# The long filter of layer 1: taps on TensorE as 32x32 tiles instead of 128x128 diagonals

**Trace summary.** The page is one execution under the profiler, slowest core; times in us unless marked ns, Lnnn a source line. Parts: engine busy times, 40 slices in busy tenths (PEclk is TensorE's granted clock), DMA queues, the critical chain, the costliest instruction groups (busy, mean ns, idle before and its releaser), DMA issues. The chain is left out here.

```text
span 4003.6 us, 62476 instructions
## 1 busy us (share of the span) xinstructions
PE 2690.6 (67%) x20718; PEld 1663.2 (42%) x20718; DVE 2183.5 (55%) x4792; ACT 1219.4 (30%) x2351; POOL 1040.7 (26%) x1029
## 2 busy tenths in 40 slices
PE   5999925434230789244837999998834293899993
PEld 3665524322230734113523444444522173676662
DVE  5555564355746289854257666661254596112565
ACT  4444401223200100122422555554423321343332
POOL 0000004100164210023413555552414670000231
PEclk9999957666555889677966999999966596799997
DMA  5100011100033000001220000001220000030112
GB/s 203 47 1 0 1 48 19 32 0 3 0 66 61 1 0 0 0 4 57 61 72 7 9 9 9 9 9 54 59 58 27 16 0 2 11 137 5 36 46 77
DMA packets 145053, 125.82 MB, mean 31 GB/s; under 512 B 55730, under 2 KB 123049, under 8 KB 144092
## 3 DMA queue, kind: packets, MB, share of 16 engines
q1 hardware_dynamic: 128956, 95.69, 8.3%
q0 software_dynamic: 15904, 27.70, 2.3%
HBM read 71.30 MB, written 53.65 MB: 31 GB/s over the span
## 5 line engine op out<-in xcount | busy, mean ns | idle before, releaser
L2533 DVE CUSTOM_DVE_ANT_0 decayed_sd<-decayed_ring,decayed_decay 128x512 f32<-128x512 f32 x512 | 332.0, 689 | 184.1 <-PE decayed_ring L2390 184.1
L441 POOL DMA_INDIRECT rows_out<-experts_y,experts_tok x217 | 211.7, 976 | 649.8 <-DVE experts_y L535 449.4
L2515 ACT ACTIVATE decayed_pt<-decayed_ring 128x512 f32<-128x512 f32 x512 | 278.1, 595 | 242.2 <-PE decayed_ring L2410 242.2
L2390 PE MATMUL decayed_ring<-decayed_k,decayed_q_own 32*128 32x512 f32 x1024 | 289.8, 669 | 2.9 <-ACT decayed_k L2494 2.9
L1928 PE MATMUL fir_ps<-fir_padded,fir_diag 128*128 128x512 f32 x480 | 208.0, 596 | 25.0 <-POOL fir_diag L1902 25.0
L2337 POOL TENSOR_TENSOR decayed_near<-decayed_sd,decayed_top 128x512 f32<-128x512 f32 x128 | 133.8, 1046 | 272.6 <-DVE decayed_top L2533 272.6
L516 DVE TENSOR_TENSOR experts_h<-experts_up,experts_g 128x256 f32<-128x256 f32 x142 | 60.3, 425 | 233.1 <-ACT experts_g L501 233.1
L200 PE MATMUL norm_turned<-all_ident,norm_xn 128*128 128x128 f32 x128 | 35.7, 434 | 217.9 <-DVE norm_xn L138 217.9
L1951 DVE SCALAR_TENSOR_TENSOR fir_acc<-fir_padded,fir_wl,fir_acc 128x512 f32<-128x512 f32 x248 | 168.2, 752 | 0.0
L2422 PE MATMUL decayed_av<-decayed_pt,decayed_v 128*32 128x256 f32 x2048 | 163.8, 392 | 0.5 <-ACT decayed_pt L2515 0.5
L690 PEld LDWEIGHTS moe_down<-moe_w,moe_h 128*128 128x128 f32 x1024 | 131.7, 192 | 56.3 <-issue 55.4
(11 more groups left out here) (552 smaller groups left out, 6595.4 us busy)
## 6 DMA issues: line engine op xcount, KB each, us to landing
rows_in<-linear_zero SPq DMA_DIRECT2D x55, 264.0 KB, 3.7
experts_tok<-rows_in SPq DMA_DIRECT2D x217, 66.0 KB, 1.8
L3w_w<-in_L_experts SPq DMA_DIRECT2D x1, 6912.0 KB, 20.8
L3w_up_bias<-bias_rows SPq DMA_DIRECT2D x1, 4608.0 KB, 31.2
L0s_w<-in_L_experts SPq DMA_DIRECT2D x1, 4112.0 KB, 12.8
L1c_rows<-rows_out SPq DMA_DIRECT2D x16, 256.0 KB, 5.1
L2c_rows<-rows_out SPq DMA_DIRECT2D x16, 256.0 KB, 5.3
L3c_rows<-rows_out SPq DMA_DIRECT2D x16, 256.0 KB, 5.3
```

What stands on the lines that cost most here:

```text
L441: pool.indirect_dma_start(m.rows_out, bass.IndirectOffsetOnAxis(tok[:, q, P:P + 1].bitcast(U32), 0), y[:, q, :], None, bounds_check=2 * NT ...
L2390: pe.matmul(bank("score", 4 * x + g)[:, :], q_own[rows, n % 2, j, qt * P:(qt + 1) * P], k[rows, n % 2, :], start=True, stop=True).then_inc ...
L2515: act.activation(pt[:, y % 2, i, :], bank("far", 4 * y + i)[:, :], ACT.Exp).then_inc(exp_ready, 1)
L2533: dve.tensor_tensor_reduce(out=sd[:, x % 2, g, :], in0=bank("score", 4 * x + g)[:, :], in1=decay[:, qt, :], scale=1.0, scalar=-3.0e38, op0 ...
```

**Timings so far.**

| | us |
|---|---|
| median of 3 runs | 4009.29 |
| lowest and highest run | 4005.13, 4013.74 |
| profiled execution | 4005.39 |
| its span | 4003.6 |

**Computes.**

```python
def causal_dwconv(x, w):
    k = w.shape[-1]
    xc = jnp.pad(jnp.transpose(x, (0, 2, 1)), ((0, 0), (0, 0), (k - 1, 0)))
    y = jax.lax.conv_general_dilated(xc, w[:, None, :], (1,), 'VALID', feature_group_count=w.shape[0], dimension_numbers=('NCH', 'OIH', 'NCH'))
    return jnp.transpose(y, (0, 2, 1))
...
vf = v.reshape(b, l, NH * DV)
fir_short = causal_dwconv(vf, fir_short_w.reshape(NH * DV, FIR_S)).reshape(b, l, NH, DV)
fir_long = causal_dwconv(vf, fir_long_w.reshape(NH * DV, FIR_L)).reshape(b, l, NH, DV)
gate_in = jnp.concatenate([x, branch_stats(fir_short), branch_stats(fir_long), branch_stats(delta_out), branch_stats(v)], -1)
```

**Modification.** The long filter is rebuilt (line numbers in this section are those of the changed kernel). 48 of its 63 taps go to TensorE instead of 30. A diagonal matrix is zero outside its four 32x32 blocks on the diagonal, so a tap is four matmuls of 32x32 tiles, one for each group of 32 channels, and the array has places for sixteen of them. Taps fall in four classes, a = tap modulo 4. Class a uses the input with its channel groups rotated by a: row group i holds channel group (i + a) mod 4, and the tile writes to that group's partitions in a bank of its own. So four consecutive taps use sixteen different tiles and four banks.

- SyncE loads the taps in four rotations (eight transfers instead of two), and makes the three rotated copies of each block's input with six transfers (lines 1906 and 1907); a block's copies wait until TensorE is done with the block two before.
- GpSimd makes the 48 tiles' diagonals in four broadcast products (line 1915).
- TensorE has 192 matmuls a block (line 1939). It waits for ScalarE's copy, the six transfers, and VectorE's sum of the block two before.
- VectorE keeps 15 long and 3 short taps; the last short step and the last addition write to the result buffers, without copies. It adds four banks one after another (line 1986). All transpositions are made per block: the input two blocks ahead (line 1953), the short result (line 1980) and the long result (line 1991).
- All loops are written out.

The diff, with the removed lines cut where the listing above has them:

```diff
@@ -1866,103 +1866,130 @@
...
-    ON_PE = 30
...
+    SHORT, LONG, G = 3, 63, 4
+    ON_PE = 48
+    LEAD = LONG - 1
     with Scope(nc, phase) as s:
...
+        wl = s.sb("wl", [P, G, LONG])
         ws = s.sb("ws", [P, SHORT])
-        diag = s.sb("diag", [P, ON_PE, P])
-        padded = s.sb("padded", [P, 2, LONG - 1 + 512])
+        unit = s.sb("unit", [P, 32])
+        diag = s.sb("diag", [P, ON_PE, 32])
+        padded = s.sb("padded", [P, G, 2, LEAD + 512])
         acc = s.sb("acc", [P, 3, 512])
-        ps = s.banks("ps", 2)
...
+        ps = [s.banks(f"ps{k}_", G) for k in range(2)]
+        loaded, unit_ready, diag_ready, preset, turned, in_ready, ps_ready, summed, tap_done, fir_done = map(
+            s.sem, ("loaded", "unit_ready", "diag_ready", "preset", "turned", "in_ready", "ps_ready", "summed", "tap_done", "fir_done"))
+        rotated = [s.sem(f"rotated{k}") for k in range(2)]
         block = s.enter_context(nc.Block())
...
+        cols = lambda n: slice(n * 512, (n + 1) * 512)
+        N_LOADS = 2 + 2 * (G - 1)
+        def reached(eng, sem, value):
+            if value > 0:
+                eng.wait_ge(sem, value)
         @block.sync
         def _(sp):
...
             sp.dma_start(ws[:, :], d["L1_fir_short"]).then_inc(loaded, 16)
+            sp.dma_start(wl[:, 0, :], d["L1_fir_long"]).then_inc(loaded, 16)
+            for a in range(1, G):
+                sp.dma_start(wl[0:P - 32 * a, a, :], d["L1_fir_long"][32 * a:P, :]).then_inc(loaded, 16)
+                sp.dma_start(wl[P - 32 * a:P, a, :], d["L1_fir_long"][0:32 * a, :]).then_inc(loaded, 16)
+            for n in range(NB):
+                k = n % 2
+                sp.wait_ge(turned, n + 1)
+                reached(sp, ps_ready, n - 1)
+                for a in range(1, G):
+                    sp.dma_start(padded[0:P - 32 * a, a, k, LEAD:], v[32 * a:P, cols(n)]).then_inc(rotated[k], 16)
+                    sp.dma_start(padded[P - 32 * a:P, a, k, LEAD:], v[0:32 * a, cols(n)]).then_inc(rotated[k], 16)
         @block.gpsimd
         def _(pool):
...
-            for j in range(ON_PE):
-                last = pool.tensor_scalar(diag[:, j, :], m.ident[:, :], wl[:, j:j + 1], None, ALU.mult)
...
+            pool.memset(padded[:, :, :, 0:LEAD], 0.0).then_inc(preset, 1)
+            pool.wait_ge(loaded, 16 * N_LOADS)
+            pool.wait_ge(unit_ready, 1)
+            for a in range(G):
+                pool.tensor_tensor(diag[:, a::G, :], unit[:, :].unsqueeze(1).to_broadcast([P, ON_PE // G, 32]),
+                                   wl[:, a, a:ON_PE:G].unsqueeze(2).to_broadcast([P, ON_PE // G, 32]), ALU.mult).then_inc(diag_ready, 1)
         @block.scalar
         def _(act):
...
+            for n in range(NB):
+                act.wait_ge(turned, n + 1)
+                reached(act, ps_ready, n - 1)
+                reached(act, fir_done, n - 1)
+                act.activation(padded[:, 0, n % 2, LEAD:], v[:, cols(n)], ACT.Copy).then_inc(in_ready, 1)
         @block.tensor
         def _(pe):
...
-                    for j in range(ON_PE):
-                        last = pe.matmul(ps[k][:, :], diag[:, j, :], padded[:, k, j:j + 512], start=(j == 0), stop=(j == ON_PE - 1))
...
+            pe.wait_ge(preset, 1)
+            pe.wait_ge(diag_ready, G)
+            for n in range(NB):
+                k = n % 2
+                pe.wait_ge(in_ready, n + 1)
+                pe.wait_ge(rotated[k], 16 * 6 * (n // 2 + 1))
+                reached(pe, summed, n - 1)
+                for t in range(ON_PE):
+                    a = t % G
+                    for i in range(G):
+                        g = (i + a) % G
+                        last = pe.matmul(ps[k][a][32 * g:32 * g + 32, :], diag[32 * i:32 * i + 32, t, :], padded[32 * i:32 * i + 32, a, k, t:t + 512],
+                                         start=(t < G), stop=(t >= ON_PE - G))
+                last.then_inc(ps_ready, 1)
         @block.vector
         def _(dve):
...
-            dve.transpose(v[:, :], vc[:, :]).then_inc(turned, 1)
...
-                    dve.tensor_tensor(acc[:, 0, :], acc[:, 0, :], ps[k][:, :], ALU.add).then_inc(tap_done, 1)
...
-                    dve.tensor_copy(fir[0][:, bass.ts(n, 512)], acc[:, 0, :]).then_inc(tap_done, 1)
...
-                    dve.tensor_copy(fir[1][:, bass.ts(n, 512)], acc[:, 2, :]).then_inc(block_done, 1)
...
-            dve.transpose(fl[:, :], fir[0][:, :]).then_inc(tap_done, 1)
-            dve.transpose(fs[:, :], fir[1][:, :]).then_inc(tap_done, 1)
+            done = [0]
+            def tap(ins):
+                done[0] += 1
+                ins.then_inc(tap_done, 1)
+                return done[0]
+            def turn(n):
+                dve.transpose(v[:, cols(n)], vc[:, cols(n)]).then_inc(turned, 1)
+            dve.tensor_reduce(unit[:, :], m.ident[:, :].rearrange("p (g c) -> p c g", c=32), AX, ALU.add).then_inc(unit_ready, 1)
+            for n in range(2):
+                turn(n)
+            dve.wait_ge(loaded, 16 * N_LOADS)
+            dve.wait_ge(preset, 1)
+            for n in range(NB):
+                x = padded[:, 0, n % 2, :]
+                dve.wait_ge(in_ready, n + 1)
+                reached(dve, fir_done, n)
+                at = [tap(dve.tensor_scalar(acc[:, 0, :], x[:, ON_PE:ON_PE + 512], wl[:, 0, ON_PE:ON_PE + 1], None, ALU.mult)),
+                      tap(dve.tensor_scalar(acc[:, 1, :], x[:, ON_PE + 1:ON_PE + 513], wl[:, 0, ON_PE + 1:ON_PE + 2], None, ALU.mult)),
+                      tap(dve.tensor_scalar(acc[:, 2, :], x[:, LONG - SHORT:LONG - SHORT + 512], ws[:, 0:1], None, ALU.mult))]
+                for j in range(2, LONG - ON_PE):
+                    t, a = ON_PE + j, j % 2
+                    dve.wait_ge(tap_done, at[a])
+                    at[a] = tap(dve.scalar_tensor_tensor(out=acc[:, a, :], in0=x[:, t:t + 512], scalar=wl[:, 0, t:t + 1], in1=acc[:, a, :], op0=ALU.mult, op1=ALU.add))
+                    if j < 4:
+                        u = j - 1
+                        dve.wait_ge(tap_done, at[2])
+                        to = acc[:, 2, :] if u == 1 else fir[1][:, cols(n)]
+                        at[2] = tap(dve.scalar_tensor_tensor(out=to, in0=x[:, LONG - SHORT + u:LONG - SHORT + u + 512], scalar=ws[:, u:u + 1], in1=acc[:, 2, :],
+                                                             op0=ALU.mult, op1=ALU.add))
+                if n + 2 < NB:
+                    turn(n + 2)
+                dve.wait_ge(tap_done, max(at))
+                dve.transpose(fs[:, cols(n)], fir[1][:, cols(n)])
+                last = tap(dve.tensor_tensor(acc[:, 0, :], acc[:, 0, :], acc[:, 1, :], ALU.add))
+                dve.wait_ge(ps_ready, n + 1)
+                for a in range(G):
+                    dve.wait_ge(tap_done, last)
+                    to = fir[0][:, cols(n)] if a == G - 1 else acc[:, 0, :]
+                    ins = dve.tensor_tensor(to, acc[:, 0, :], ps[n % 2][a][:, :], ALU.add)
+                    if a < G - 1:
+                        last = tap(ins)
+                ins.then_inc(summed, 1)
+                dve.wait_ge(summed, n + 1)
+                dve.transpose(fl[:, cols(n)], fir[0][:, cols(n)]).then_inc(fir_done, 1)
+            dve.wait_ge(fir_done, NB)
 def branch_stats_phase(nc, phase, m, branches, centred, squared, stats, stats_t):
```

More of the change, by code:

```diff
@@ L1917, in _ @@
         @block.tensor
         def _(pe):
-            pe.sem_inc(ps_ready, 2)
-            pe.wait_ge(diag_ready, 1)
-            with pe.Fori(0, NB // 2) as i:
-                for k in range(2):
-                    n = i * 2 + k
-                    pe.wait_ge(in_ready, n + 1)
-                    pe.wait_ge(block_done, n + 1)
-                    for j in range(ON_PE):
-                        last = pe.matmul(ps[k][:, :], diag[:, j, :], padded[:, k, j:j + 512], start=(j == 0), stop=(j == ON_PE - 1))
-                    last.then_inc(ps_ready, 1)
+            pe.wait_ge(preset, 1)
@@ L1931, in _ @@
         @block.vector
         def _(dve):
-            dve.sem_inc(block_done, 2)
-            dve.wait_ge(loaded, 32)
-            dve.transpose(v[:, :], vc[:, :]).then_inc(turned, 1)
-            with dve.Fori(0, NB // 2) as i:
-                for k in range(2):
-                    n = i * 2 + k
-                    dve.wait_ge(in_ready, n + 1)
-                    dve.wait_ge(block_done, n + 2)
-                    last_of = {}
-                    for c, (a, t, first) in enumerate(steps):
-                        x = padded[:, k, t:t + 512] if a < 2 else padded[:, k, LONG - SHORT + t:LONG - SHORT + t + 512]
-                        tap = wl[:, t:t + 1] if a < 2 else ws[:, t:t + 1]
-                        if first:
-                            ins = dve.tensor_scalar(acc[:, a, :], x, tap, None, ALU.mult)
-                        else:
-                            dve.wait_ge(tap_done, n * K + last_of[a] + 1)
```

(12 more changed lines are left out.)

27 lines of the change are left out of this document (removed).

**Forecast.** VectorE was to bound the changed filter: block 0 ends at 1420.5 us, five blocks of 17.1 and two of 16.5 follow to 1539.0, 99.5 less than 1638.5. Forecast 3909 us, range 3898 to 3946.

**Outcome.** Run time went down by 2.4%.

The changed kernel takes 3908.02 us (median of four runs, 3906.33 to 3912.06); the kernel before took 4008.97 beside it (4005.13 to 4013.74). The ratio is 0.9758, 95% interval 0.9747 to 0.977. The prediction was 3909. The profiled execution took 3908.68 us, its span is 3906.9.

What follows compares the result with a forecast made beforehand.

Steps and rivals of the forecast that it cites:

- The bound and its period: Filter stage: VectorE sets the pace at 17.1 us per block, 16.5 in the last two, and hides TensorE from the second block.
- Block 0: First block of the filter: TensorE begins at 1403.5 us, VectorE waits from 1412.4 to 1416.6, the block ends at 1420.5.
- TensorE's block: TensorE's 384 passes per filter block: 11.2 us, set by instruction supply, above 10.4 for sixteen tiles streaming together.
- the fetch: Supply of TensorE's written-out instructions: at least 3.73 us per 128 passes with their weight loads.
- The rotations: Rotated input copies: 1.7 to 15.3 us per block, started when TensorE finishes the block two before, hidden in later blocks.
- TensorE waiting for the rotations: Sign in the filter stage that would show the prediction wrong: TensorE held up by the rotated copies of a block's input.
- The start: Before block 0: tap loads landed at 1398.6 us, GpSimd's diagonals done at 1402.6, rotated copies at 1404.4 at the latest.
- The clock: TensorE in the filter: 3.4 us at half clock at the start; if in every block, 1.7 us more, 12.9 in all, covered.
- The banks: Rival: a tap's four matmuls, sharing one bank, exclude one another; 166 us per block, over 5,000 in all; chance 0.01.
- the column strips: Rival: TensorE's four column strips run in turn, 41.5 us per block, 101 us more, 4110; chance 0.08.
- moderate TensorE bound: Rival: half clock or fetches slowed by rotations keep TensorE the bound, 20.7 us per block at half clock, 3944; chance 0.11.
- No effect: Rival: some other hold keeps the filter's block period near 26 us, time 4009; chance 0.03.

Runs made afterwards that it cites:

- the halves: The changed kernel with its 48 taps, each TensorE matmul of 512 columns issued as two of 256: 3955.08 us (one run).

**Why the prediction held, step by step.**

- **The bound and its period.** Predicted: VectorE, 17.1 us. Measured: VectorE, 16.82. The taps were right (11.19 predicted, 11.13). The dependent steps were priced at 0.81 us each from one pair in the earlier trace rows and take 0.76 and 0.72: 3.65 for five, not 4.05. The transpositions, 1.20 predicted, take 1.22; the closing one with its step 0.82, not 0.67. Seven periods came out 1.9 us shorter than in the sum.
- **Block 0.** From the scan's end to the end of block 0, 27.1 us were predicted and 29.0 measured (1390.3 to 1419.28): TensorE started 0.8 later, its block was 1.3 longer, the closing 0.2 shorter. The two errors of 1.9 cancel, and the 99.5 us met to the tenth is luck of that size.
- **TensorE's block.** The size of this term was wrong, and so was its cause. Predicted: 11.2 us, set by the fetch, above 10.4 for the tiles. Measured: 12.1 us (384 times 31.5 ns, the pace with 52 taps), set by the tiles; the rows' 12.92 have the end of the pipe in them. The fetch's price was right, as the halves show, but it was the smaller of the two. VectorE's period hid the error.
- **The rotations.** This step was missed in part. The prediction let a block's copies start when TensorE is done with the block two before. But SyncE waits for the turned input first, and that transposition stands at the end of VectorE's taps of the block two before. For block 7, in the timeline of the changed kernel:

```profile
1497.66 0.70 DVE L1953 STREAM_TRANSPOSE L_b<-L_b 128x512 f32<-128x512 f32 x1
...
1498.39 0.52 SPq L1906 DMA_DIRECT2D fir_padded<-L_b  x1
...
1501.81 0.59 SPq L1907 DMA_DIRECT2D fir_padded<-L_b  x1
```

  The last copy is issued at 1501.81 and TensorE starts at 1504.40, 6.7 us after the turn and not far behind its own last block. It waits in four blocks as a result. TensorE waiting for the rotations was named beforehand as a sign of being wrong; here it is wrong for this step alone, as the wait costs nothing while VectorE needs 16.8 us and TensorE 12.
- **The start.** GpSimd's build was predicted at 4 us and took 3.81. The copies overlap: the sixth is issued at 1398.39, and TensorE starts 2.8 us later, where the sum took up to 5.1 and the bound in turn was 15.3. SyncE issues them 0.64 us apart rather than 0.39. The slowing of VectorE beside GpSimd was mis-sized: 0.6 us predicted; the first four steps take 4.33 us (1396.52 to 1400.85) where a later block needs 1.86 for them (three of 0.40 and one of 0.66). VectorE's wait of 3.6 us for TensorE hid those 2.5.
- **The clock.** 3.4 us at half were predicted at the start, 3.1 were seen (1401.18 to 1404.3); later it fell in two of the blocks, hidden as predicted.
- **The rivals.** The banks and the column strips are out by measurement. A moderate TensorE bound exists, but not by the causes that this rival gave: the clock was at half only at the start and in two blocks, and the rotations did not slow the fetch to a bound. It begins between 52 and 56 taps, by the tiles, or when the matmuls are halved, by the fetch. No effect is out by the 99.5 us.

**What to carry to other kernels.**

Where a change shortens both of two balanced engines, price each engine's period from rows of its own, and then look how far the slower one covers the other: here the hidden 12 us per block had the wrong cause and size, and the forecast still held. A cover that is left over is room to move work: four more taps made the stage 17 us shorter, four beyond them did not make it shorter still. Small matmuls written out have two prices, one by columns and one by number of instructions, and the larger of them counts; a loop whose body stays in the buffer takes away the second, and one whose body does not stay was slower than no loop.

**What the runs showed of the hardware.**

- Sixteen 32x32 tiles run a pass of 512 columns in 31.5 ns (52 taps, at full clock: 3279 passes in 103.2 us), where full-size passes take 432: 13.7 side by side, not 16. The shared bank, the order and the fetch are not the reason, by the runs above. With 256 columns a pass takes about 20 ns, not half, so part of it goes with the number of passes. The Trainium skill (TensorE: Matmul & The Clock Gate, Part 3, Measured speedup vs the span model) adds about 4 ns for each further tile of a pack. An estimate by that page: 432 and 15 times 4 are 492 ns for sixteen, 30.8 each, and 17.3 at 256 columns. The first is near the measurement, the second below it; what the rest is stays open.
- A VectorE multiply of 0.48 us takes 1.07 to 1.18 us while GpSimd multiplies with a broadcast operand; a multiply-add goes from 0.74 to 1.33. How long it takes follows GpSimd's product: beside products of 256, 384, 416 and 448 columns (32, 48, 52 and 56 taps) VectorE's second and third multiply start 0.76, 0.99, 1.04 and 1.10 us apart, against 0.40 alone. GpSimd's products themselves take 0.73, 0.95, 1.01 and 1.07 us, so about one VectorE step passes for each of them.
- A copy from SBUF to SBUF mostly occupies SyncE's queue for 0.60 us. The loads of the earlier trace rows take 0.35 and 0.43, but the eight loads of the changed kernel 0.35 to 0.60.
- The granted clock fell in the block behind a pause of TensorE of 2.03 us and within a pause of 3.91, and stayed full after one of 2.00.
